# Moving waits, loads and half a bias add in a two-layer graph kernel on one core

## What was changed

Seven things move. ScalarE loads windows 0 to 6 of a tile instead of 9 to 15, and waits only for the stored steps that those need (`need_low`); SyncE loads windows 7 to 15. SyncE loads a tile's x1 after the windows of the next tile. The bias of a tile's lower half is added in PSUM by a product of a row of ones with a row of biases, and ScalarE's relu reads that half from PSUM; VectorE adds the bias of the upper half alone. GpSimd gathers six groups before its first scatter instead of four. In the sort ScalarE copies only the upper element of each pair back, and VectorE reads the lower one from PSUM. In the loop over the open tiles VectorE waits for the stores of x1 at the end of the first tile, and not ahead of it. Two register loads of SyncE and ScalarE are made earlier.

```diff
 AHEAD = 4
+EARLY = 6
 AT_ONCE = 2
...
         need_s = sb("need_s", [1, STEPS], I32)
+        need_low = sb("need_low", [1, STEPS], I32)
         visit_i = sb("visit_i", [P, BCOLS], I32)
...
         b_b = sb("b_b", [P, FEAT])
+        b_row = sb("b_row", [1, HALF_ROWS * FEAT])
         eps = sb("eps", [P, 1])
...
+        def upper_of(keys, dist):
+
+            return keys.rearrange("p (a t d) -> p a t d", t=2, d=dist)[:, :, 1, :]
+
         def planned(tile):
...
+            done = sp.value_load(plan[0:1, PLAN:PLAN + 1], min_val=0, max_val=STEPS - 2)
+            left = sp.value_load(plan[0:1, PLAN + 1:PLAN + 2], min_val=1, max_val=STEPS - 1)
             sp.wait_ge(y_ready, 2 * (TURNED - 1))
...
             sp.wait_ge(y_ready, 2 * TURNED)
-            done = sp.value_load(plan[0:1, PLAN:PLAN + 1], min_val=0, max_val=STEPS - 2)
-            left = sp.value_load(plan[0:1, PLAN + 1:PLAN + 2], min_val=1, max_val=STEPS - 1)
             with sp.Fori(0, left) as i:
...
             sp.dma_start(starts[:], starts_d.unsqueeze(0)).then_inc(starts_in, 16)
+
+            def l1_x1(t):
+                if t >= 2:
+                    sp.wait_ge(z_ready, t - 1)
+                sp.dma_start(x1_in[t % 2], x1_table[tile_rows(t), :].rearrange("(p c) f -> p c f", p=P)).then_inc(x1_back[t % 2], 16)
...
                 sp.sem_inc(sp_stands, 1)
-                for first in range(0, SP_WINDOWS, BATCH):
+                for first in range(ACT_WINDOWS, TROWS, BATCH):
                     firsts = [first_row(sp, t, c) for c in range(first, first + BATCH)]
...
                         sp.dma_start(win[t % 2][:, first + k, :], edge_rows[bass.ds(row, P), :]).then_inc(win_in[t % 2], 16)
-                if t >= 2:
-                    sp.wait_ge(z_ready, t - 1)
-                sp.dma_start(x1_in[t % 2], x1_table[tile_rows(t), :].rearrange("(p c) f -> p c f", p=P)).then_inc(x1_back[t % 2], 16)
+                if t >= 1:
+                    l1_x1(t - 1)
                 if t == 2:
...
                     sp.dma_start(block_rows[:, 1].unsqueeze(0), before_b, allow_slow_non_contiguous=True).then_inc(before_out, 16)
+            l1_x1(STEPS - 1)
...
             pool.wait_ge(idx_kept, 1)
-            for g in range(AHEAD):
+            for g in range(EARLY):
                 l0_gather(g)
...
                         pool.wait_ge(c0_out[n], 16 * C0_PAIRS)
-                if g + AHEAD < GROUPS:
+                if EARLY <= g + AHEAD < GROUPS:
                     l0_gather(g + AHEAD)
...
                 to = KT[0] if n % 2 == 0 else K[0]
-                act.activation(to[:], p_turn[n % 2], ACT.Copy).then_inc(untangled, 1)
+                d = 2 ** (ROW_LEVELS - 1) if n % 2 else 2 ** (n // 2)
+                act.activation(upper_of(to[:], d), upper_of(p_turn[n % 2], d), ACT.Copy).then_inc(untangled, 1)
...
             act.wait_ge(plan_ready, 1)
+            done = act.value_load(plan[0:1, PLAN:PLAN + 1], min_val=0, max_val=STEPS - 2)
+            left = act.value_load(plan[0:1, PLAN + 1:PLAN + 2], min_val=1, max_val=STEPS - 1)
             for s in range(FIRST, PLAN):
...
-            done = act.value_load(plan[0:1, PLAN:PLAN + 1], min_val=0, max_val=STEPS - 2)
-            left = act.value_load(plan[0:1, PLAN + 1:PLAN + 2], min_val=1, max_val=STEPS - 1)
             turns_keep(TURNED - 1)
...
                     act.wait_ge(g_psum, 2 * (t - 1))
-                stored = act.value_load(need[0:1, t:t + 1], min_val=16, max_val=16 * STEPS)
+                stored = act.value_load(need_low[0:1, t:t + 1], min_val=16, max_val=16 * STEPS)
                 act.wait_ge(rows_out, stored)
...
             def windows(t, first, last):
-                for c in range(SP_WINDOWS + first, SP_WINDOWS + last):
+                for c in range(first, last):
                     row = first_row(act, t, c)
...
                 rows = slice(h * HALF_ROWS, (h + 1) * HALF_ROWS)
-                act.wait_ge(gz_ready, 2 * t + h + 1)
+                if h == 0:
+                    act.wait_ge(g_psum, 2 * t + 1)
+                else:
+                    act.wait_ge(gz_ready, t + 1)
                 if t >= 1:
                     act.wait_ge(z_ready, t)
-                act.activation(gr_p[:, rows, :], gz[:, rows, :], ACT.Relu).then_inc(gr_ready, 1)
+                from_ = gz if h else gp[t % 2]
+                act.activation(gr_p[:, rows, :], from_[:, rows, :], ACT.Relu).then_inc(gr_ready, 1)
...
                 pe.wait_ge(hot_ready, 2 * t + h + 1)
-                if t >= 2:
-                    pe.wait_ge(gz_ready, 2 * (t - 2) + h + 1)
+                if t >= 2 and h == 0:
+                    pe.wait_ge(gr_ready, 2 * (t - 2) + 1)
+                elif t >= 2:
+                    pe.wait_ge(gz_ready, t - 1)
+                if h == 0:
+                    pe.matmul(gp[t % 2][:, 0:HALF_ROWS, :].rearrange("p c f -> p (c f)"), ones_row[:], b_row[:],
+                              start=True, stop=False)
                 for c in range(h * HALF_ROWS, (h + 1) * HALF_ROWS):
-                    ins = pe.matmul(gp[t % 2][:, c, :], hot[t % 2][:, c, :], win[t % 2][:, c, 0:FEAT], start=True, stop=True)
+                    ins = pe.matmul(gp[t % 2][:, c, :], hot[t % 2][:, c, :], win[t % 2][:, c, 0:FEAT], start=h == 1,
+                                    stop=h == 1 or c == HALF_ROWS - 1)
                 ins.then_inc(g_psum, 1)
...
-            def exchange(bufs, cur, dist, mirrored=False, ends_phase=None):
+            def exchange(bufs, cur, dist, mirrored=False, ends_phase=None, lower_keys=None):
...
                 left, right = a[:, :, 0, :], a[:, :, 1, :]
+                if lower_keys is not None:
+                    left = lower_keys.rearrange("p (a t d) -> p a t d", t=2, d=dist)[:, :, 0, :]
                 back = slice(None, None, -1) if mirrored and dist > 1 else slice(None)
...
                 dve.wait_ge(w_turned, 1)
+                mark(dve.tensor_copy(b_row[:].rearrange("a (c f) -> a c f", f=FEAT),
+                                     b_b[0:1, :].unsqueeze(1).broadcast_to([1, HALF_ROWS, FEAT])))
                 link(dve.memset(w_two[:], 0.0))
...
                 for d in range(m, -1, -1):
-                    cur = exchange(KT, cur, 2 ** d, ends_phase=turn_ready if d == 0 else None)
+                    cur = exchange(KT, cur, 2 ** d, ends_phase=turn_ready if d == 0 else None,
+                                   lower_keys=p_turn[0] if d == m else None)
                 dve.wait_ge(untangled, 2 * m + 2)
...
                 for d in range(ROW_LEVELS - 1, -1, -1):
-                    cur = exchange(K, cur, 2 ** d, ends_phase=sort_done if d == 0 and level == LEVELS else None)
+                    cur = exchange(K, cur, 2 ** d, ends_phase=sort_done if d == 0 and level == LEVELS else None,
+                                   lower_keys=p_turn[1] if d == ROW_LEVELS - 1 else None)
             dve.wait_ge(sort_done, 1)
...
                 dve.wait_ge(left_out, (i + 1) * 16)
+                dve.wait_ge(x1_out, 16 * TURNED)
                 dve.wait_ge(x_turned, i + TURNED)
...
-            dve.wait_ge(x1_out, 16 * (PLAN - FIRST))
+            dve.wait_ge(x1_ready, TURNED)
             dve.sem_inc(left_dve, LD)
...
             dve.wait_ge(starts_in, 16)
+            then(dve.tensor_scalar(need_s[:], starts[0:1, ACT_WINDOWS - 1:BLOCKS:TROWS], float(P + STEP_ROWS - 1), None, ALU.add))
+            then(dve.tensor_scalar(need_low[:], need_s[:], 10, 4, ALU.logical_shift_right, ALU.logical_shift_left))
             then(dve.tensor_scalar(need_s[:], starts[0:1, TROWS - 1:BLOCKS:TROWS], float(P + STEP_ROWS - 1), None, ALU.add))
...
-            def l1_bias(t, h):
-                rows = upper_rows if h else lower_rows
-                dve.wait_ge(g_psum, 2 * t + h + 1)
+            def l1_bias(t):
+                rows = upper_rows
+                dve.wait_ge(g_psum, 2 * t + 2)
                 if t >= 1:
-                    dve.wait_ge(gr_ready, 2 * (t - 1) + h + 1)
-                dve.tensor_tensor(gz[:, rows, :], gp[t % 2][:, rows, :], b_b[:].unsqueeze(1).broadcast_to([P, TROWS // 2, FEAT]),
+                    dve.wait_ge(gr_ready, 2 * t)
+                dve.tensor_tensor(gz[:, rows, :], gp[t % 2][:, rows, :], b_b[:].unsqueeze(1).broadcast_to([P, HALF_ROWS, FEAT]),
                                   ALU.add).then_inc(gz_ready, 1)
...
                 if t < STEPS:
-                    l1_bias(t, 0)
+                    l1_bias(t)
                 if t + 1 < STEPS:
                     l1_hot(t + 1, 1)
-                if t < STEPS:
-                    l1_bias(t, 1)
                 if t >= 1:
```

## The program it belongs to

```python
def reference(x, src, dst, edge_attr, u, W1, b1, W2, b2, W, b):
    # layer 0, over N = 100000 nodes of 64 and 50000 edges of 32; row = src, every batch index is 0
    seg_sum = segment_sum(edge_attr, src)
    seg_max = where(cnt > 0, segment_max(edge_attr, src), 0)
    seg_mean = seg_sum / maximum(cnt, 1)
    h = relu(concatenate([seg_sum, seg_max, seg_mean, u[batch]], axis=1) @ W1 + b1)
    x = layernorm(x + h @ W2 + b2)
    # layer 1
    aggr = segment_sum(x[dst], src)
    return layernorm(x + relu(aggr @ W.T + b))
```

## The kernel as it stood

| what | us |
|---|---|
| time, median of 3 runs (1844.37, 1853.14, 1854.11) | 1853.14 |
| profiled execution: its time | 1841.47 |
| profiled execution: span | 1839.7 |
| VectorE busy, of the 300 us from 1500 to 1800 | 272.24 |
| GpSimd busy, same stretch | 217.16 |
| ScalarE busy, same stretch | 70.35 |
| VectorE's compare in the sort, 128x256 (L1191), mean | 0.425 |
| ScalarE's copy of a turned tile, 128x512 (L751), mean | 0.597 |
| ScalarE's activation of 128x1024 (L930), mean | 1.056 |
| TensorE's 96x512 product (L1046), mean | 1.081 |
| TensorE's 16 products of a layer 1 tile, back to back | 7.09 |

### One profiled run, no edit

One profiled execution on the slowest core, in us unless ns is written; L12 is line 12 of the kernel. 1 busy time (PEld: TensorE's weight loads), 2 busy tenths in 40 slices (PEclk: granted clock), 3 DMA queues, 4 the chain that ended last, 5 costly groups with the idle time before them and its releaser, 6 DMA issues. The chain is left out here.

```text
span 1839.7 us, 21047 instructions
## 1 busy us (share of the span) xinstructions
PE 1059.5 (58%) x4207; PEld 853.2 (46%) x4207; DVE 1367.7 (74%) x2252; ACT 666.7 (36%) x1430; POOL 1199.6 (65%) x1301
## 2 busy tenths in 40 slices
PE   0111557667666776676667666622566666666663
PEld 0010335445444554454445544521566666666663
DVE  9468666776677667766776677654799999999897
ACT  0000135555555555555555555420122222222222
POOL 0002677777777777777777777617777777777750
PEclk9999997665665656666655666565555555555555
DMA  5564456445544554455445544533677777777773
GB/s 111 159 260 175 160 152 207 137 142 153 165 136 141 156 164 136 141 158 162 136 142 159 160 139 144 182 108 73 164 192 203 195 189 194 199 195 193 189 177 94
DMA packets 226118, 296.38 MB, mean 161 GB/s; under 512 B 146667, under 2 KB 146963, under 8 KB 225772
## 3 DMA queue, kind: packets, MB, share of 16 engines
q1 hardware_dynamic: 118847, 174.20, 30.3%
q0 software_dynamic: 42336, 54.31, 13.8%
q10 hardware_dynamic: 64788, 66.40, 11.0%
HBM read 157.73 MB, written 137.01 MB: 160 GB/s over the span
## 5 line engine op out<-in xcount | busy, mean ns | idle before, releaser
L655 POOL DMA_INDIRECT ring<-edge_pairs,pair_idx x392 | 377.8, 964 | 176.3 <-issue 117.9
L655 POOL DMA_INDIRECT ring<-xw_table,dst_idx x392 | 373.1, 952 | 156.9 <-issue 115.0
L659 POOL DMA_INDIRECT delta_table<-ring,row_idx x392 | 384.7, 981 | 131.6 <-issue 114.2
L1046 PE MATMUL wide<-feats,w 96*128 96x512 f32 x196 | 192.0, 1081 | 267.7 <-DVE feats L1344 267.7
L787 ACT ACTIVATE wide<-pair_tile,xneg 128x64 f32<-128x64 f32 x720 | 178.3, 299 | 211.5 <-DVE xneg L1359 205.7
L1111 PE MATMUL wide<-pair_tile 128*128 128x64 f32 x800 | 177.2, 423 | 118.3 <-DVE pair_tile L1547 118.3
L1111 PEld LDWEIGHTS wide<-pair_tile 128*128 128x128 f32 x800 | 172.5, 332 | 124.0 <-DVE pair_tile L1547 124.0
L1111 PE MATMUL feat_banks<-pair_tile 128*128 128x64 f32 x768 | 170.1, 423 | 103.2 <-DVE pair_tile L1547 103.2
L1053 PEld LDWEIGHTS p_rows<-w,hidden_ring 128*128 128x128 f32 x784 | 193.0, 330 | 50.6 <-issue 50.6
L1111 PEld LDWEIGHTS feat_banks<-pair_tile 128*128 128x128 f32 x768 | 165.6, 332 | 107.7 <-DVE pair_tile L1547 107.7
L1046 PEld LDWEIGHTS wide<-feats,w 96*128 96x128 f32 x196 | 46.0, 292 | 352.9 <-DVE feats L1344 352.9
(11 more groups left out here) (251 smaller groups left out, 1709.6 us busy)
## 6 DMA issues: line engine op xcount, KB each, us to landing
delta_table<-c_tile SPq DMA_DIRECT2D x49, 512.0 KB, 2.7
pair_tile<-delta_table SPq DMA_DIRECT2D x49, 512.0 KB, 5.7
x_table<-pair_tile ACTq DMA_DIRECT2D x49, 512.0 KB, 4.6
pair_tile<-x_table SPq DMA_DIRECT2D x49, 512.0 KB
pair_tile<-in_x SPq DMA_DIRECT2D x48, 512.0 KB, 4.5
xw_table<-pair_tile SPq DMA_DIRECT2D x44, 512.0 KB, 2.8
pair_tile<-edge_rows SPq DMA_DIRECT2D x441, 32.5 KB
edge_rows<-ring POOLq DMA_DIRECT2D x49, 260.0 KB
```

The source lines that it names most:

```text
L655: pool.indirect_dma_start(out=target, out_offset=None, in_=table, in_offset=bass.IndirectOffsetOnAxis(ap=at, axis=0)).then_inc(ready, 16)
L659: pool.indirect_dma_start(out=table, in_=source, in_offset=None, out_offset=bass.IndirectOffsetOnAxis(ap=at, axis=0)).then_inc(ready, 16)
L1046: pe.matmul(hid_p, w1[:], feats[n][:], start=True, stop=True).then_inc(hid_psum, 1)
```

## Expected

The prediction took GpSimd, at 10.99 us a step, to pace the second layer. Handover -6.5, sort -2.5, early gathers 0, tail -2 and steady layer 1 0 summed to -11: 1842 us, range 1831 to 1852.

## Measured

Change in run time: +0.5%.

The changed kernel took 1861.78 us (median of 5 runs, 1857.97 to 1862.86) against 1852.58 us before (5 runs): ratio 1.005, 95% interval 1.0028 to 1.0073. It is slower by about 9 us; 1842 us was forecast.

What follows compares the result with a forecast made beforehand.

Steps and rivals of the forecast that it cites:

- layer 1 in steady state: Layer 1's tiles between start and tail: GpSimd paces them at 10.99 us a step, so the change was priced at 0.
- the tail: End of layer 1, behind the last store: two bias halves fewer and windows up to a microsecond earlier, -2 us.
- the strongest other side: Layer 1: bias product lengthens the window-buffer loop to 11.4 us a tile, losing 20 us; about 1861 us; slower 0.07.
- The half bias as a gain: VectorE in layer 1: the 49 x 0.6 = 30 us seemingly promised should not come; the lost add only becomes waiting.
- The start of layer 1: GpSimd's first gather of layer 1, at 1231.45 before, comes earlier: handover -6.5, sort -2.5, early gathers 0; -9 us.
- handover: Between layers: open tile's load no longer waits for the x1 store; chain to GpSimd's first gather starts earlier, -6.5 us.
- sort: In the sort, 14 copies of 0.6 us halve, -0.23 us each, less the new bias copy: -2.5 us.
- early gathers: Six groups gathered before the first scatter: 0, since the scatter of group 2 waits for VectorE's delta anyway.

## Afterwards

### Why the prediction was wrong

**The main cause.** The kernel became slower, 1861.78 against 1852.58 us, because a tile of layer 1 took 11.56 us in the profile after and 10.94 in the one before, and two parts of the change do that together: the bias product on TensorE and SyncE's later load of x1. The product puts off the end of a tile's masked products by 2.07 us. SyncE's windows for the tile after next wait for that end, and the x1 load now stands behind those windows; so its 512 KB go out about 3 us ahead of the moment at which ScalarE reads a later tile's need from SBUF into a register, instead of 1.3 us. That one-number load then takes 0.70 us at the median instead of 0.28. ScalarE runs in order: load, windows, relu; VectorE's sum waits for the relu and ScalarE's next square for VectorE, so the delay goes round once a tile. With x1 put back alone the kernel took 1842.38 us, 0.9966 of the kernel before (0.9954 to 0.9979), its load 0.28 us, its tile 11.12 us. With the half bias and the late x1 alone put into the kernel before it took 1863.01 us, 1.0069 (1.0052 to 1.0086), load 0.72 us, tile 11.48 us. With the product alone there was no loss (1848.26 us, 1.000), and none with the product taken out of the changed kernel (1844.79 us, 0.9993).

Two other ways in which a late x1 could cost time can be looked up in the profile after. VectorE's add that reads x1 never stood waiting for it from 1320 to 1770 us. But SyncE's own read of the need slowed too, from 0.57 to 1.11 us on the mean, ahead of its windows, and at four tiles of the same stretch VectorE waited 1.9 to 4.0 us for windows, before at none. So a part of the loss goes round the other loop, through the products and SyncE's windows: about a sixth of the chain that ended last, from 1320 to 1770 us, lies on TensorE, SyncE and the windows, the rest on ScalarE and VectorE. No run takes these two parts apart.

**The step that failed: layer 1 in steady state, priced at zero.** The forecast said that GpSimd paces layer 1 at 10.99 us a step and waits for nobody, so that a change on the other engines becomes waiting. GpSimd does run freely; its steps took 10.93 us in both profiles. But it did not pace the tiles, even before the change. After ScalarE or SyncE has read how many stored steps a tile needs, the next thing it can do is to wait for them; from 1310 us on each went on within 0.34 and 0.36 us (medians; 0.69 at most) in both profiles, so neither stood waiting for GpSimd. And in the profile before the chain that ended last runs through ScalarE and VectorE alone from 1320 to 1770 us. Their loop turned in 10.76 us at its quickest and 10.94 on the mean; that the mean is as long as GpSimd's step hid which of the two held. What lengthens this loop lengthens layer 1. The page before pointed at it: GpSimd's share of the chain is 1%, ScalarE's and VectorE's 25%. Over 44 tiles the loss was 0.65 us each, +28.4 us, against a forecast sum of -11. The profile of before was a quick execution, 11 us under its median; by the medians the loss is nearer 0.43 us a tile, an estimate from 9.2 us of the medians, 9.3 of the earlier start and 0.5 of the tail.

**The rival with the right time and half the mechanism.** The forecast named as the strongest other side a longer loop through the bias product, at 1861 us, and gave slower 0.07. The product was sized at 1.1 us and took 2.07: the page's 1.081 us is the mean of one instruction, and a 512-column float32 product is two of them (196 for 98 groups). But that loop alone wasn't the cause, since the kernel before with the product alone lost nothing; that the time came out at 1861 is luck. My first account after the result, that the product's time itself was the loss, fell with that run too.

**The half bias as a gain.** VectorE's add of 0.68 us a tile became idle time, as forecast: VectorE's mean wait ahead of its sum was 0.79 us before and 1.48 in the changed kernel with x1 put back (1.78 with the late x1). The kernel before with the half bias alone stood at 1.000.

**The start of layer 1.** Forecast -9 (handover -6.5, sort -2.5, early gathers 0). In the two profiles compared the first gather of layer 1 came 9.3 us earlier, but this agreement is partly luck. Over all seven profiles it started at 1229.2 to 1231.4 us in the three kernels with the old start and at 1222.2 to 1224.9 in the four with the new one, 6.7 us apart on the mean. The sort gave 3.4 us of it, by the first gather of layer 0 (169.6 to 170.9 against 165.8 to 167.0): the 14 copies lost 3.0 (0.595 to 0.383 us each). The first scatter also came 3.4 us earlier, so six early gathers gave nothing more. The handover gave about 2.2 us on the mean (2.9 in the two profiles compared), not 6.5: the open tile's load went out 13.3 us earlier (1199.65 to 1186.32), about 7 of them by the moved wait, but VectorE's add on it stood 8.9 us behind that load instead of 5.2. The load now travels together with the stores of the tile before. The rest came in layer 0. The changed kernel with only x1 put back, which keeps this start, stood 0.3% under the kernel before.

**The tail.** Forecast -2; from the 45th tile's scaling to the end of the span it was -0.5.

**What stays open.** That the place of the x1 load makes the register load slow is shown by moving x1 alone. That the x1 data on their way hold it up is inferred from when it slows: they land 4.6 us after their issue at the median, and the read is slow 2 to 3.5 us after it. The shared path itself no run separates. The Trainium skill has something near: its page "Runtime: NRT & Kernel Launch" (Instruction fetch mechanics) says that a register load takes about 200 ns a register, uncached over AXI and as a round trip, but it speaks of loads from HBM; and its page "SBUF — State Buffer" (SBUF: two separate sides) puts DMA traffic on AXI ports. No run here shows which way a register load from SBUF goes; undisturbed it took 0.28 us, more than that figure. Also open is whether the changed kernel without the product, at 11.20 us a tile, is slower there than the kernel before at all: were the 11 us by which the profile of before lies under its median all in the 44 tiles, 0.25 each, a median execution would take 11.19 us a tile (an estimate; only one profile of it was kept).

### What to carry to other kernels

When one engine free-runs at the pace of a loop, look for other loops that turn in nearly the same time: a wait of some tenths between two engines once a tile is a sign. And ask who waits for the free-running engine: if nobody does, it isn't the pace. Price the engine's own queue too, register loads and DMA issues in order ahead of a compute instruction, since neither counts as busy. And where a large transfer moves, ask what small reads now fall into it; keep register loads out of that time, or read the number earlier, where the engine waits anyway (this last wasn't tried).

### What the runs showed of the hardware

A register load of one number from SBUF took 0.26 to 0.30 us where nothing disturbed it. On ScalarE all 40 stayed there in the kernel before, where they began 1.3 us after the issue of a 512 KB load into SBUF; at the same distance in two other kernels 64 of 78 did, and the rest took up to 0.79 us. Of those that began 2 to 3.5 us after the issue, in the four kernels with the late x1, 58 of 64 took 0.48 to 1.16 us. From 4 us on 47 of 69 took 0.30 us or less, and the rest up to 0.82. SyncE's loads slowed as well: its read of `need` took 1.11 us on the mean in the changed kernel and 0.57 us before.
